# A graph kernel on one core: the final update as a pipeline over chunks of four blocks, gate sums in the message pass, node rows one step later

## The edit

In `second_rows` VectorE's part of a chunk moves from one step after the norm to two steps after, the loop gets one step more, and the stores go after every second chunk. In the message pass one instruction multiplies a block of `x1` with the gate's weights and sums it, once in eight visits, after the products of the scatter and before the next scaling; the product itself goes to a scratch row. The update is written as a loop over steps for each engine, with a chunk in each of ten stages at a time: ScalarE scales by the count (stage 0), VectorE adds the offset (1), TensorE transposes `x1` (1) and the messages (2), VectorE and ScalarE copy them out (2), TensorE multiplies (3), VectorE adds the bias (3), ScalarE squares and takes the root (4), VectorE scales (5), ScalarE clips at 0 and multiplies with the gate (6), VectorE mixes and sums (7), ScalarE squares and takes the root (8), VectorE normalizes (9), SP stores the chunk. On each engine a step does its latest stage first. GpSimd has no part in it. The update's semaphores are 24. The core of the diff (left out: the constructor of the new class, which gives out buffers and semaphores, and the body of `update` that falls away and stands above):

```diff
@@ -1640,7 +1640,7 @@
     kept, sent = K.dmas("h1_kept"), K.dmas("rows2_kept")
     by_row = lambda name, n: K.vec["L0_gnn_" + name].unsqueeze(1).broadcast_to([P, n, F])
     rows_at, nodes_at = [], []
-    for step in range(len(CHUNKS) + 1):
+    for step in range(len(CHUNKS) + 2):
         if step < len(CHUNKS):
             a, z = CHUNKS[step]
             w = (z - a) * P
@@ -1656,8 +1656,8 @@
             turned.after(act)
             copied.done(act.activation(h1_T[:, a * P:z * P], K.ps[:, step % 2, 0:w], ACT.Identity, bias=K.gain1[:, 1:2],
                                        scale=K.gain1[:, 0:1]))
-        if step:
-            c = step - 1
+        c = step - 1
+        if 0 <= c < len(CHUNKS):
             a, z = CHUNKS[c]
             bank = 2 + 2 * (c % 2)
             pe.wait_ge(copied.sem, c + 1)
@@ -1668,7 +1668,11 @@
                 last = pe.matmul(K.ps[:, bank + j // 2, j % 2 * 144:j % 2 * 144 + 144], h1_T[:, (a + j) * P:(a + j + 1) * P],
                                  K.W2[:, :], start=True, stop=True)
             multiplied.done(last)
-            multiplied.after(dve)
+        c = step - 2
+        if 0 <= c < len(CHUNKS):
+            a, z = CHUNKS[c]
+            bank = 2 + 2 * (c % 2)
+            dve.wait_ge(multiplied.sem, c + 1)
             for j in range(0, z - a, 2):
                 n, b = min(2, z - a - j), a + j
                 got = K.ps[:, bank + j // 2, 0:n * 144].rearrange("p (n w) -> p n w", n=n)
@@ -1682,8 +1686,8 @@
             half.step(dve, lambda: dve.tensor_tensor(h1[:, a:z, :], h1[:, a:z, :], by_row("g1", z - a), ALU.mult))
             half.after(dve)
             whole.done(dve.tensor_tensor(h1[:, a:z, :], h1[:, a:z, :], by_row("bn1", z - a), ALU.add))
-            if c % 4 == 3 or c == len(CHUNKS) - 1:
-                a = CHUNKS[c // 4 * 4][0]
+            if c % 2 or c == len(CHUNKS) - 1:
+                a = CHUNKS[c // 2 * 2][0]
                 for relay in (rows_out, nodes_out, copied, whole):
                     relay.after(sp)
                 load(sp, sent, rows(K.rows2)[:, a:z, :], stage[:, a:z, :])
@@ -2024,6 +2028,7 @@
     at = NB * F + U * G * (P // 2 + P + MW)
     WT = K.RL[:, at:at + SLOTS + G * U]
     assert at + SLOTS + G * U <= REGION
+    gate_products = K.RA[:, REGION - F:REGION]
     eps = K.node_small[:, 0, 2 * U * G:2 * U * G + 1]
     squares, rstd = (K.node_small[:, 0, k * U * G:(k + 1) * U * G].rearrange("p (u g) -> p u g", u=U) for k in range(2))
     iota, minus_beta = K.ps[:, 1, 0:P], K.ps[:, 1, P:P + F]
@@ -2127,48 +2132,225 @@
                 last = pe.matmul(psB[:, j, 0:MW], onehotW[:, v, j, :], rhs[:, v, j, :], start=True, stop=True)
             last.then_inc(scattered.at(v), 1)
             ones.weight(i, v + AHEAD)
+            b = at // SPAN
+            if at % SPAN == 4 and b < NB:
+                dve.tensor_tensor_reduce(out=gate_products, in0=K.x1[:, b, :], in1=K.vec["gate_w_row"], scale=1.0, scalar=0.0,
+                                         op0=ALU.mult, op1=ALU.add, accum_out=K.node_small[:, 1, b:b + 1])
             scales(i, v + 1, lambda j: adder.emit(i, v, j, blocks_dve(at, j)))
     for v in range(2):
         pool.wait_ge(gather.arrived.at(v), K.arrived_before[v])
 
+class UpdateStage:
...
+    def blocks(self, buffer, c, a, z):
+        return buffer[:, c % 2, 0:(z - a) * F].rearrange("p (b w) -> p b w", w=F)
+    def bank(self, k, c, a, z):
+        return self.K.ps[:, k + c % 2, 0:(z - a) * F]
+UPDATE_STEPS = len(CHUNKS) + 9
+def update_prepare(S):
+    K, dve, act = S.K, S.K.dve, S.K.act
+    small, gated = K.relay("update_small"), K.relay("update_gated")
+    gated.done(act.activation(S.gate, S.gate, ACT.Sigmoid, bias=K.gate_b[:, 0:1]))
+    small.done(dve.tensor_scalar(S.row, K.count[:, :], 1e-8, None, ALU.add))
+    small.done(dve.tensor_scalar(S.valid, K.count[:, :], 0.0, None, ALU.is_gt))
+    small.done(dve.memset(S.eps, EPS))
+    small.step(dve, lambda: dve.reciprocal(S.row, S.row))
+    small.step(dve, lambda: dve.tensor_tensor(S.row, S.row, S.valid, ALU.mult))
+    small.step(dve, lambda: dve.tensor_tensor(S.carried, S.acc[:, :, F], S.row, ALU.mult))
+    small.after(act, dve)
+    gated.after(act, dve)
+    small.done(dve.tensor_scalar(S.kept, S.gate, -1.0, 2.0, ALU.mult, ALU.add))
+    small.after(dve)
+def update_act(S):
+    act, K = S.K.act, S.K
+    for step in range(UPDATE_STEPS):
+        at = chunk(step, 8)
+        if at:
+            c, a, z = at
+            act.wait_ge(S.centred, c + 1)
+            for b in range(a, z):
+                last = act.activation(S.junk[:, b - a, :], S.new[:, b, :], ACT.Square, bias=S.minus_mean[:, b:b + 1],
+                                      accum_out=S.squares[:, 1, b:b + 1])
+            last.then_inc(S.squared1, 1)
+            act.wait_ge(S.squared1, c + 1)
+            act.activation(S.rstd[:, 1, a:z], S.squares[:, 1, a:z], ACT.Sqrt, scale=1.0 / F, bias=S.eps).then_inc(S.spread1, 1)
+        at = chunk(step, 6)
+        if at:
+            c, a, z = at
+            act.wait_ge(S.whole, c + 1)
+            for b in range(a, z):
+                last = act.activation(S.new[:, b, :], S.new[:, b, :], ACT.Relu, scale=S.gate[:, b:b + 1])
+            last.then_inc(S.relued, 1)
+        at = chunk(step, 4)
+        if at:
+            c, a, z = at
+            act.wait_ge(S.added, c + 1)
+            for b in range(a, z):
+                last = act.activation(S.junk[:, b - a, :], S.new[:, b, :], ACT.Square, accum_out=S.squares[:, 0, b:b + 1])
+            last.then_inc(S.squared, 1)
+            act.wait_ge(S.squared, c + 1)
+            act.activation(S.rstd[:, 0, a:z], S.squares[:, 0, a:z], ACT.Sqrt, scale=1.0 / F, bias=S.eps).then_inc(S.spread, 1)
+        at = chunk(step, 2)
+        if at:
+            c, a, z = at
+            act.wait_ge(S.m_turned, c + 1)
+            at_least(act, S.multiplied, c - 1)
+            act.activation(S.mT[:, c % 2, 0:(z - a) * P], S.bank(2, c, a, z), ACT.Copy).then_inc(S.m_out, 1)
+        at = chunk(step, 0)
+        if at:
+            c, a, z = at
+            to = S.blocks(S.scaled_rows, c, a, z)
+            at_least(act, S.made, c - 1)
+            for b in range(a, z):
+                last = act.activation(to[:, b - a, :], S.acc[:, b, 0:F], ACT.Copy, scale=S.row[:, b:b + 1])
+            last.then_inc(S.scaled, 1)
+def update_dve(S):
+    dve, K = S.K.dve, S.K
+    for step in range(UPDATE_STEPS):
+        at = chunk(step, 9)
+        if at:
+            c, a, z = at
+            dve.wait_ge(S.spread1, c + 1)
+            dve.reciprocal(S.rstd[:, 1, a:z], S.rstd[:, 1, a:z]).then_inc(S.rooted1, 1)
+            dve.wait_ge(S.rooted1, c + 1)
+            for b in range(a, z):
+                last = dve.tensor_scalar(S.new[:, b, :], S.new[:, b, :], S.minus_mean[:, b:b + 1], S.rstd[:, 1, b:b + 1],
+                                         ALU.add, ALU.mult)
+            last.then_inc(S.finished, 1)
+        at = chunk(step, 7)
+        if at:
+            c, a, z = at
+            dve.wait_ge(S.relued, c + 1)
+            for b in range(a, z):
+                last = dve.scalar_tensor_tensor(S.new[:, b, :], S.x1[:, b, :], S.kept[:, b:b + 1], S.new[:, b, :], ALU.mult, ALU.add)
+            last.then_inc(S.mixed, 1)
+            dve.wait_ge(S.mixed, c + 1)
+            dve.tensor_reduce(S.sums[:, a:z], S.new[:, a:z, :], AX.X, ALU.add).then_inc(S.summed, 1)
+            dve.wait_ge(S.summed, c + 1)
+            dve.tensor_scalar(S.minus_mean[:, a:z], S.sums[:, a:z], -1.0 / F, None, ALU.mult).then_inc(S.centred, 1)
+        at = chunk(step, 5)
+        if at:
+            c, a, z = at
+            by_row = lambda name: K.vec["L1_gnn_" + name].unsqueeze(1).broadcast_to([P, z - a, F])
+            dve.wait_ge(S.spread, c + 1)
+            dve.reciprocal(S.rstd[:, 0, a:z], S.rstd[:, 0, a:z]).then_inc(S.rooted, 1)
+            dve.wait_ge(S.rooted, c + 1)
+            for b in range(a, z):
+                last = dve.scalar_tensor_tensor(S.new[:, b, :], S.new[:, b, :], S.rstd[:, 0, b:b + 1], K.vec["L1_gnn_upd_g"],
+                                                ALU.mult, ALU.mult)
+            last.then_inc(S.half, 1)
+            dve.wait_ge(S.half, c + 1)
+            dve.tensor_tensor(S.new[:, a:z, :], S.new[:, a:z, :], by_row("upd_beta"), ALU.add).then_inc(S.whole, 1)
+        at = chunk(step, 3)
+        if at:
+            c, a, z = at
+            dve.wait_ge(S.multiplied, c + 1)
+            dve.tensor_tensor(S.new[:, a:z, :], S.bank(4, c, a, z).rearrange("p (b w) -> p b w", w=F),
+                              K.vec["L1_gnn_upd_b"].unsqueeze(1).broadcast_to([P, z - a, F]), ALU.add).then_inc(S.added, 1)
+        at = chunk(step, 2)
+        if at:
+            c, a, z = at
+            dve.wait_ge(S.x_turned, c + 1)
+            at_least(dve, S.multiplied, c - 1)
+            dve.tensor_copy(S.xT[:, c % 2, 0:(z - a) * P], S.bank(0, c, a, z)).then_inc(S.x_out, 1)
+        at = chunk(step, 1)
+        if at:
```

(80 more changed lines are left out.)

34 lines of the change are left out of this document (removed).

## What the kernel has to compute

```python
# attention layer l = 1, 2 (8 heads of 16), h = elu(attention(h)) + residual, then a layer norm
alpha = leaky_relu(a_src[src] + a_dst[dst] + a_edge); alpha = softmax over the edges of each destination
h1 = layer_norm(elu(gat(x)) + h0);  h2 = layer_norm(elu(gat(h1)) + h1);  x1 = layer_norm(x + [h0,h1,h2] @ jk_w.T + jk_b)
# message pass and update
m    = relu(layer_norm([x1[dst], x1[src]] @ msg_w + msg_b)) * edge_weight
agg  = segment_mean(m, dst)
u    = relu(layer_norm([x1, agg] @ upd_w + upd_b))
gate = sigmoid(x1 @ gate_w + gate_b)
out  = layer_norm(x1 + gate * u + (1 - gate) * x1)
```

## The kernel as it stood

| | us |
|---|---|
| median of 3 runs (lowest, highest) | 6871.97 (6871.73, 6880.71) |
| the profiled execution: its time | 6885.68 |
| its span, first to last instruction | 6883.9 |
| busy in the span: TensorE, VectorE, ScalarE, GpSimd | 5212.1, 4697.7, 2969.1, 4732.3 |
| granted TensorE clock, mean, as a share of 2.4 GHz | 0.813 |

### Its profile

The page is one execution under the profiler, slowest core; times in us unless marked ns, Lnnn a source line. Parts: engine busy times, 40 slices in busy tenths (PEclk is TensorE's granted clock), DMA queues, the critical chain, the costliest instruction groups (busy, mean ns, idle before and its releaser), DMA issues. The chain is left out here.

```text
span 6883.9 us, 140924 instructions
## 1 busy us (share of the span) xinstructions
PE 5212.1 (76%) x33770; PEld 4596.3 (67%) x33770; DVE 4697.7 (68%) x15479; ACT 2969.1 (43%) x10150; POOL 4732.3 (69%) x4913
## 2 busy tenths in 40 slices
PE   4888888888886388888888898757767676676652
PEld 4667776776775377777777887656666666666652
DVE  4777777777776456666666666567777777777766
ACT  2444444444443322222222222266666666666642
POOL 4777777777773277777777777417777777777763
PEclk7898989899897566666666666679999999999986
DMA  8544444444443222222222222232222222222220
GB/s 166 151 116 116 116 116 116 116 116 116 115 116 89 77 62 63 64 63 62 63 64 63 63 62 64 48 91 54 54 54 54 54 54 54 54 54 54 54 39 19
DMA packets 334903, 537.82 MB, mean 78 GB/s; under 512 B 105550, under 2 KB 222815, under 8 KB 333393
## 3 DMA queue, kind: packets, MB, share of 16 engines
q0 software_dynamic: 182080, 441.08, 25.6%
q1 hardware_dynamic: 142758, 83.65, 4.6%
q10 hardware_dynamic: 9323, 4.08, 0.3%
HBM read 491.47 MB, written 42.61 MB: 78 GB/s over the span
## 5 line engine op out<-in xcount | busy, mean ns | idle before, releaser
L976 POOL DMA_INDIRECT arena<-rows,slot_src x3232 | 3088.7, 956 | 1026.5 <-issue 915.4
L759 POOL DMA_INDIRECT arena<-msg_rows,slot_src x1624 | 1536.0, 946 | 495.1 <-issue 488.8
L2066 PE MATMUL psum<-arena 128*128 x3248 | 708.9, 302 | 591.6 <-DVE arena L2086 386.8
L1169 ACT ACTIVATE arena<-psum 128x512 f32<-128x512 bf16 x808 | 480.3, 594 | 1295.5 <-PE psum L1018 1276.9
L2066 PEld LDWEIGHTS psum<-arena 128*128 128x128 f32 x3248 | 526.5, 204 | 659.8 <-issue 659.6
L1058 PE MATMUL psum<-arena 128*128 128x145 f32 x3232 | 957.3, 386 | 0.0
L1305 DVE TENSOR_TENSOR arena<-arena,psum 128x290 f32 x1616 | 731.0, 452 | 323.4 <-DVE arena L1305 313.7
L1060 PE MATMUL psum<-arena 128*128 128x145 f32 x3232 | 882.3, 364 | 0.0
L1073 PE MATMUL psum<-arena 128*128 x3232 | 681.4, 343 | 263.1 <-DVE arena L1285 159.9
L1437 DVE TENSOR_TENSOR arena<-arena,psum 128x129 f32 x1616 | 468.8, 290 | 543.4 <-PE psum L2127 479.7
L1073 PEld LDWEIGHTS psum<-arena 128*128 128x128 f32 x3232 | 518.1, 212 | 388.6 <-issue 361.1
(11 more groups left out here) (347 smaller groups left out, 9312.8 us busy)
## 6 DMA issues: line engine op xcount, KB each, us to landing
arena<-rows,slot_src POOLq DMA_INDIRECT x3232
arena<-msg_rows,slot_src POOLq DMA_INDIRECT x1624
arena<-slot_keys SPq DMA_DIRECT2D x100, 128.0 KB
edge_alpha<-arena SPq DMA_DIRECT2D x50, 128.0 KB
arena<-edge_alpha SPq DMA_DIRECT2D x50, 128.0 KB
slot_keys<-lane_keys SPq DMA_DIRECT2D x24, 256.0 KB
arena<-rows SPq DMA_DIRECT2D x6, 1024.0 KB, 10.2
rows<-arena SPq DMA_DIRECT2D x4, 822.0 KB
```

The lines of the kernel that those rows point to most:

```text
L759: pool.indirect_dma_start(out=self.buffer[:, v % U, j, :], out_offset=None, in_=self.source, in_offset=bass.IndirectOffsetOnAxis(ap=K.SRC[ ...
L976: pool.indirect_dma_start(out=E.rowbuf[:, r, j, :], out_offset=None, in_=E.source, in_offset=bass.IndirectOffsetOnAxis(ap=K.SRC[:, at:at + ...
L1169: act.activation(E.onehotT[:, v % 2, :, :], E.psT, ACT.Copy).then_inc(E.turned, 1)
L2066: pe.matmul(psH[b][:, j, :], onehotT[:, b, j, :], K.by_dst[:, bass.ds(blocks(v, j), 1), :].rearrange("p b w -> p (b w)"), start=True, stop ...
```

## A guess before measuring

GpSimd's gathers were taken to bound the message pass; in the update no two engines worked well together. −36 + 2 − 77.5 = −111.5 from 6885.68 gave 6774, and with runs' median 13.7 lower, 6761; range 6744 to 6796.

## Measured

Run time went down by 1.8%.

The changed kernel takes 6749.98 us (median of four runs, 6745.24 to 6754.19); the kernel before took 6872.89 us beside it (6871.73 to 6880.71). The ratio is 0.9819, 95% interval 0.9805 to 0.9833: 123 us less. The forecast was 6761 with a range of 6744 to 6796. The profiled execution took 6748.9 us, its span is 6747.1 (before 6883.9).

The account below looks back on a forecast made before the run.

Parts of the forecast that it names:

- between the passes: Stage between the edge passes: steps of 3.15 us and stores in pairs save 36 us, bounds 28 and 38.
- gate products in the message pass: Message pass: 49 VectorE products fit its idle time but slow gathers by 0.04 us each, +2 us, bounds 0 and +15.
- update: preparation, steps 0 to 2: Start of the update: preparation 1.6 us and the first three steps 4.4 us, together 6.0 us.
- steps 3 to 8: Update: loop across VectorE and TensorE sets the step, 44.4 us at 1.2 GHz, 33.2 at 2.4; middle taken, 39.
- steps 9 to 12: Update, full steps: VectorE's work of 7.8 us per chunk covers TensorE, 31.2 us together.
- steps 13 to 21: Update, draining: one stage of full chunks after another gone, steps from 7.0 down to 0.6 us, 36.2 us together.
- behind the last operation: End of the update, after VectorE's last operation: a 54 KB store and semaphore clears, last operation at 6800.4, end at 6806.4.
- update in all, difference: Whole update as a pipeline: 77.5 us less, bounds 55 and 84.
- (a): Update: two nearly full engines, VectorE and ScalarE, alternate and steps don't close up; 16 us more, 6777; chance 0.2.
- (b): Message pass: each gate product holds up gathers by 0.31 us; 13 us more than taken, 6774; chance 0.12.
- (c): Between the passes nothing is gained, TensorE with PSUM banks or stores setting the step; 6797; chance 0.06.
- (d): Message pass: gate products delay scatters until GpSimd stops; at 3 us each the kernel is slower, about 6906; chance 0.02.

## Afterwards

### Why the prediction was right, and where its sizes were off

The direction, the three places and the mechanisms that set each of them were as forecast; the time came out 11 us below the forecast and inside the range. Every term that was off erred towards too long a time, so no error covered another. By its own terms:

| term | forecast, us | measured, us |
|---|---|---|
| between the passes | −36 | −38.5 (alone: −37.4) |
| gate products in the message pass | +2 | 0 |
| update: preparation, steps 0 to 2 | 6.0 | 5.8 |
| steps 3 to 8 | 39 | 34.9 |
| steps 9 to 12 | 31.2 | 29.8 |
| steps 13 to 21 | 36.2 | 34.3 |
| behind the last operation | 6.0 | 5.6 |
| update in all, difference | −77.5 | −85.7 |
| sum | −111.5 | −124.2 |

**Between the passes.** The step was put at 3.15 us and was 3.01. Two things were off, and their effects were small because VectorE sets the step: TensorE was expected to stay at its lower clock, near VectorE's load, and was granted 0.92. The steps gave 34.5 us where 33 were put down (VectorE's end 40.1 us after the first norm, 74.6 before), and the finer stores 4 where 3 were put down: 7.0 us lie between VectorE's last operation and the load, and 11.0 with stores in fours.

**Gate products.** The 2 us came from reading the 12 ns between the mean gathers of the two passes as a price of VectorE's two-operand instructions. With eight times the number nothing was lost, so for these products that reading was wrong. What makes a gather beside two scans take 1.26 us stays open; it wasn't tried.

**Steps 3 to 8.** The loop was named rightly, and its price at the upper clock shows: 4.87 us while the clock is 1.00 (forecast 5.0). The 7.4 us at the lower level don't show anywhere: the next steps took 6.5, 6.5 and 6.4 us at a granted clock of 0.74, the first of them with 2.17 us of waiting for the products, the others with 0.21 and none, so there VectorE's own work was already the bound. The middle that was taken, 39, was too high; the term came near its 2.4 GHz bound of 33.2. The experiment with the bias add last shows that this loop was the bound in the first four of these steps: with it the six take 27.8 us.

**Steps 9 to 12.** 7.44 us instead of 7.8: the 512-wide passes and the groups of four overlap their neighbours more than was put down (2.5 us for the four passes instead of 2.7, 1.03 for the normalizing instead of 1.11), while the three small operations cost the 0.5 that was put down. ScalarE, thought to be nearly as full with 7.1 us, has 25.14 of 30 us, 6.3 in a step: the squares that take no bias last 295 ns, and only those with one 390, which is half of the difference. Rival (a), two engines that alternate, did not come about: VectorE was 98% busy. That ScalarE was less full than thought is one possible reason, but it isn't shown, and the step before speaks against it: from 6668.8 to 6675.2 ScalarE was busy 6.29 us of 6.4 and VectorE 6.16, side by side. Steps 13 to 21 are off in the same way and by about the same share.

**The end.** 5.6 us against 6.0, as forecast.

**What the update's gain consists of.** The prediction counts GpSimd's share as work that falls away. The rows of before show that it was more than that: the operations that VectorE and GpSimd share (L1466) get in each other's way. Shortest, middle and longest of one, in ns:

```profile
L1466 DVE TENSOR_TENSOR arena<-arena,node_small x18: 1695/1744/5237, 6705.2 to 6867.0; 128x1536 f32<-128x1536 f32 x18
...
L1466 POOL TENSOR_TENSOR arena<-arena,node_small x6: 2967/5889/17754, 6710.5 to 6861.1; 128x1664 f32<-128x1664 f32 x6
```

The longest, 17.75 us on GpSimd, began at 6821.37 beside nine of VectorE's with both operands in SBUF, which ended at 6836.3, and it ended 2.8 us behind them. On VectorE four stretches of such operations took 11.2, 11.3, 13.6 and 7.8 us where the same counts undisturbed took 5.1, 5.1, 10.1 and 5.1: an estimate of 18 us of VectorE's 135. So leaving GpSimd out took this standing still away, whatever the form of the loop, and gave its quarter of the work to VectorE. What the two come to in the 85.7 us no run shows: neither the old form without GpSimd nor a pipeline with its quarter was run.

**Rivals.** (a) would have shown as idle time on VectorE from step 9 on; there is 0.7 us in 30. (b) would have made the 392 products cost 0.31 us each, some 120 us; they cost 1 at most. (c) would have left the 85.6 us; alone that part gave 37.4. (d) is answered by the same run as (b): even 0.36 us in every visit, 141 us of VectorE's time in all, doesn't reach the gathers.

What the prediction did not see at all are the 9.8 us between the message pass and the update. They stand in both kernels, so they changed nothing in the sum, but they were worth as much as the move of the gate products.

### What to carry to other kernels

When a stage becomes a pipeline, look for the loop that goes across engines within a step: what another engine needs from you is to be made ahead of your wait for that engine, not behind it (7 us of 110 here, in the steps where no engine was full). Work put on an engine that waits anyway, in a stage that another engine sets, was free here: 0.36 us in a visit where the engine had 1.3 us of waits. Work moved to an idle engine brings something only if the two don't hold each other up: 0.61 us moved from VectorE to GpSimd came back as 0.64.

### What the runs showed that was not expected

- **The end of the phase with the message pass costs 9.8 us**, in which GpSimd clears semaphores and all engines meet again; with the clears beside the next stage the gap is 0.33 us and the update as long as ever (110.4).
- **TensorE's granted clock** was not what the rows of before gave: between the passes it was 0.59 with 36.1 of 74 us busy, and 0.92 with 22.1 of 41. In the update it was 1.00 in 6648 to 6658, and 0.50 from 6708, where TensorE is busy 9.0 of 18 us. No run here was made to tell apart what decides it.
- **ScalarE's square with accumulation** takes 295 ns without a bias column and 390 with one, for the same 128 columns; the two groups of the changed kernel's update:

```profile
L2202 ACT ACTIVATE arena<-arena 128x128 f32<-128x128 f32 x49 | 19.1, 390 | 12.1 <-DVE arena L2262 12.0
...
L2219 ACT ACTIVATE arena<-arena 128x128 f32<-128x128 f32 x49 | 14.4, 295 | 2.2 <-DVE arena L2280 2.2
```

- **VectorE and GpSimd**: products with both operands in SBUF didn't slow indirect gathers (944 ns throughout), yet a 512-wide add of GpSimd's held up VectorE's groups of four (1.77 for 1.13 us) and not its copy out of PSUM (0.69), and in the update of before such operations stretched each other to three times their length and more.
